# Layer 1's output bias in the folded values, four powers at once, and gathered tiles added ahead of the sums

## The chip, the cores and the metric

The kernel runs on one core of one Trainium2 chip. The metric is the device time of one execution, in microseconds (us), the median of several runs. TensorE multiplies matrices, VectorE and ScalarE work element by element, GpSimd does so too and issues the gathers, and SyncE issues plain transfers.

## The reference

The input x has 4 sequences of 512 tokens with 256 channels; a context has 64 keys with 192 channels for each sequence. Four blocks follow each other, each added to x through a gate:

```
x = x + tanh(g_xattn[0]) * attention0(layernorm(x), context)
x = x + tanh(g_ffn[0])   * experts(layernorm(x))        # top 2 of 8
x = x + tanh(g_xattn[1]) * attention1(layernorm(x), context)
x = x + tanh(g_ffn[1])   * network(layernorm(x))
```

attention1 has 16 heads of 64 channels, a softmax over the 64 keys, and ends in out @ w_out + b_out. All is float32. The change is in attention1 and around it.

## The kernel before

**Tiles and stages.** The 2048 tokens are 16 tiles of 128, kept in SBUF as xres. The stages run one behind the other: attention of layer 0, the experts (whose rows are stored in DRAM by slot), the fold of layer 1's values, layer 1's attention, the last network. Each stage is a block in which every engine has its own queue, in program order, and waits on semaphores; a block begins when all engines have ended the one before.

**Three pieces for one product.** float32 operands are split into a high and a low part, and each product is three matmuls (high by high, low by high, high by low).

**The fold (fold, line 1200).** For each of 8 pairs of heads, TensorE projects the context to values (line 1304), ScalarE copies them block-diagonally (line 1256), and TensorE multiplies them by w_out (line 1314, `fold_values`). Keys and values are so folded that row h x 64 + k of the result holds what key k of head h adds to the output if its probability is 1. ScalarE stores this times the gate as the high part (line 1262), VectorE makes the low part (line 1280). Beside it GpSimd gathers two expert rows for each token of the tiles 0 to 10 (line 1243), and VectorE adds them, weighted, to xres (line 1287, `combine`). At the start VectorE also makes bos, the output bias b_out times the gate (line 1273).

**The attention (attend1, line 1326).** The loop is written out by hand: `turns` (line 1361) goes over i and calls the stages of each engine for tile i + d, in the order of the list. Within one turn i:
- TensorE: transposed probabilities of tile i-2, scores of tile i (12 matmuls), output of tile i-2 (24 matmuls, line 1404), transposed normalised tokens of tile i+2.
- ScalarE: high parts, the exponential of tile i-1, the copy of the scores of tile i.
- GpSimd (line 1465): `normalise` multiplies the exponentials of tile i-1 by their reciprocals (line 1441, waits for recd, set by the sums), `centre` subtracts the maxima from the scores of tile i (line 1445), `rstd` is a power for the layer norm of tile i+3 (line 1437), `bias` adds bos to xres of tile i (line 1451), `rstd_mlp` is a power for the last network's layer norm of tile i-4 (line 1455), and `gather` starts gather number i+1 (line 1463). Gathers 0 to 9 are the two expert rows of tiles 11 to 15, into two buffers.
- VectorE (line 1530): `residual` of tile i-3 (line 1507, waits for the output and for the bias), low parts (lines 1486, 1498), `layer_norm` of tile i+2 (line 1482), `sums` of the exponentials of tile i-1 and their reciprocals (lines 1490, 1492), `maxima` of the scores of tile i (line 1502), `combine` number i (line 1526, waits for gather i), `stats` for the layer norm of tile i+3 (lines 1474 to 1478), and `stats_mlp` (lines 1512 to 1518) for the last network's layer norm of tile i-3.

Turns run from -3 to 18 on VectorE. The exponentials, sums and maxima of a tile are 128x1024 elements, an added row is 128x256.

Of the kernel before, what the change touches and what calls it, by code (L numbers as in the profile page):

```python
# [13 lines left out]
ALU = mybir.AluOpType  # L14
# [8 lines left out]
P = 128  # L23
B, S, C = 4, 512, 256
# [3 lines left out]
TILES = NTOK // P  # L28
# [8 lines left out]
EPS = 1e-5  # L37
# [1120 lines left out]
def attention1(nc, c, second, ys_dram, ys_stored, xres, gates, mhalf, slots, wsel, mv1, rs1):  # L1158


    with ExitStack() as keep:
        def sbuf(name, shape, dt=F32):
            return keep.enter_context(nc.sbuf_tensor(f"a1_{name}", shape, dt))

        bos = sbuf("bo_scaled", [P, C])
        bh, bl = (sbuf(f"b_{s}", [P, B, PAIRS, C], F32R) for s in ("hi", "lo"))
        fold(nc, c, second, ys_dram, ys_stored, xres, gates, slots, wsel, bh, bl, bos)
        attend1(nc, c, xres, mhalf, second.keys_hi, second.keys_lo, bh, bl, bos, mv1, rs1, ys_dram, slots, wsel)


class SecondWeights:
# [25 lines left out]
            eng.dma_start(wide[:, js, :], w.rearrange("(j p) c -> p j c", p=P)[:, js, :]).then_inc(self.wide_in[h], 16)  # L1197


def fold(nc, c, second, ys_dram, ys_stored, xres, gates, slots, wsel, fh, fl, bos):  # L1200


    with ExitStack() as ctx:
# [7 lines left out]
        yg = sbuf("gathered", [P, DEPTH, TOPK, C])  # L1211
        wide = sbuf("wide", [P, PAIRS, C])
        th = sbuf("projected", [P, 2, B * P])
        ps_kv = ctx.enter_context(nc.psum_tensor("foldv_ps_kv", [P, 2, 512], F32))
        ps_f = ctx.enter_context(nc.psum_tensor("foldv_ps_f", [P, 2, 2, 512], F32))
        g_in = [sem(f"gathered{n}") for n in range(DEPTH)]
# [13 lines left out]
        with nc.Block() as block:  # L1230
# [38 lines left out]
            @block.vector  # L1269
            def _(dve):  # L1270
                for p in range(2):
                    dve.memset(th[:, p], 0.0).then_inc(cleared, 1)
                dve.tensor_scalar(bos[:], c("bout1"), gates[:, 1:2], None, ALU.mult)

                def folded_low(j):
                    for m in range(2):
                        dve.wait_ge(fhi, 2 * j + m + 1)
                        src, dst = folded(fl, j, m)
                        _, hi = folded(fh, j, m)
                        dve.scalar_tensor_tensor(out=dst, in0=src, scalar=gates[:, 1:2], in1=hi.bitcast(F32),  # L1280
                                                 op0=ALU.mult, op1=ALU.subtract).then_inc(flo, 1)

                def combine(t, n):
                    dve.wait_ge(g_in[t % DEPTH], 16 * TOPK * (t // DEPTH + 1))
                    if n:
                        dve.wait_ge(comb, TOPK * t + 1)
                    dve.scalar_tensor_tensor(out=xres[:, t, :], in0=yg[:, t % DEPTH, n, :], scalar=wsel[:, n, t:t + 1],
                                             in1=xres[:, t, :], op0=ALU.mult, op1=ALU.add).then_inc(comb, 1)

                for j in range(PAIRS):  # L1290
                    for t in range(j * COMBINED_FIRST // PAIRS, (j + 1) * COMBINED_FIRST // PAIRS):
                        for n in range(TOPK):
                            combine(t, n)
                    folded_low(j)

            @block.tensor
            def _(pe):
# [9 lines left out]
                def fold_values(j):  # L1307
                    p = j % 2
                    pe.wait_ge(second.wide_in[j * 2 // PAIRS], 32)
                    pe.wait_ge(kvd, 2 * (j + 1))  # L1310
                    if j >= 2:
                        pe.wait_ge(flo, 2 * (j - 1))
                    for b in range(B):
                        mm = nc.tensor.matmul(ps_f[:, p, b // 2, (b % 2) * C:(b % 2 + 1) * C], th[:, p, b * P:(b + 1) * P], wide[:, j, :], start=True, stop=True)
                        if b % 2:
                            mm.then_inc(f_ready, 1)

# [5 lines left out]
                        project(j + 2)  # L1323


def attend1(nc, c, xres, mhalf, ah, al, bh, bl, bos, mv1, rs1, ys_dram, slots, wsel):
    with ExitStack() as ctx:
        def sbuf(name, shape, dt=F32):
            return ctx.enter_context(nc.sbuf_tensor(f"att1_{name}", shape, dt))
# [4 lines left out]
        def bank(name, *n):  # L1334
# [1 line left out]

        st, mv = sbuf("ln_stats", [P, 2, 6]), sbuf("ln_mean_var", [P, 2, 2])
        ve, rs = sbuf("ln_var_eps", [P, 2]), sbuf("ln_rstd", [P, 2])
        st2, ve2 = sbuf("mlp_ln_stats", [P, 2, 6]), sbuf("mlp_ln_var_eps", [P, 2])
        xn = sbuf("xn", [P, 2, C])  # L1340
        xh, xl = sbuf("xt_hi", [P, 2, C], F32R), sbuf("xt_lo", [P, 2, C], F32R)
        sc = sbuf("scores", [P, 2, HK])
# [5 lines left out]
        ps_s, ps_p = bank("ps_scores", 2, 2), bank("ps_pt", 2)  # L1348
        ps_x, ps_y = bank("ps_xt", 1), bank("ps_y", 1)
        (xt_ready, s_ready, pt_ready, y_ready, xhi, phi, expd, lnve, lnrs, lndone, xlo, maxd, cent, sumd, recd, plo,  # L1350
         resd, xbias, normd, copied, st2d, ve2d, rs2d) = (sem(n) for n in (
             "xt_ready", "scores_ready", "pt_ready", "y_ready", "xt_hi_done", "pt_hi_done", "exp_done", "ln_ve_done", "ln_rstd_done", "ln_done", "xt_lo_done", "max_done", "centred", "sum_done", "recip_done",
             "pt_lo_done", "residual_done", "bias_added", "probs_normed", "scores_copied", "mlp_ln_stats_done", "mlp_ln_ve_done", "mlp_ln_rstd_done"))

        def wide(a):
            return a.rearrange("p (h o) -> p h o", o=1).broadcast_to([P, H, KV])
# [10 lines left out]
        with nc.Block() as block:  # L1367
# [66 lines left out]
            def _(pool):  # L1434
# [9 lines left out]
                    pool.wait_ge(maxd, t + 1)  # L1444
                    pool.tensor_tensor(heads(sc[:, p, :]), heads(sc[:, p, :]), wide(mx[:, p, :]), ALU.subtract).then_inc(cent, 1)  # L1445

                def bias(t, p):
                    pool.wait_ge(s_ready, t + 1)
                    pool.wait_ge(lnrs, 1)
                    xt = xres[:, t:t + 1, :].rearrange("p o c -> p (o c)")  # L1450
                    pool.tensor_tensor(xt, xt, bos[:], ALU.add).then_inc(xbias, 1)

                def rstd_mlp(t, p):
                    pool.wait_ge(ve2d, t + 1)
                    pool.tensor_tensor(rs1[:, t:t + 1], ve2[:, p:p + 1], mhalf[:], ALU.pow).then_inc(rs2d, 1)

                def gather(g, p):

                    t, n = COMBINED_FIRST + g // TOPK, g % TOPK
                    if g < GATHERS:  # L1460
                        if g >= TOPK:
                            pool.wait_ge(comb, g - TOPK + 1)
                        pool.indirect_dma_start(yg[:, n, :], None, ys_dram,
                                                bass.IndirectOffsetOnAxis(ap=slots[:, n, t:t + 1], axis=0)).then_inc(g_in[n], 16)
                turns(((normalise, -1), (centre, 0), (rstd, 3), (bias, 0), (rstd_mlp, -4), (gather, 1)), -3, TILES + 4)

            @block.vector
            def _(dve):
# [34 lines left out]

                def residual(t, p):
                    dve.wait_ge(y_ready, t + 1)
                    dve.wait_ge(xbias, t + 1)
                    dve.tensor_tensor(tile_of(t), ps_y[:, 0, 0:C], tile_of(t), ALU.add).then_inc(resd, 1)

                def stats_mlp(t, p):

                    dve.wait_ge(resd, t + 1)
                    dve.bn_stats(st2[:, p, :], xres[:, t, :]).then_inc(st2d, 1)
                    dve.wait_ge(st2d, 2 * t + 1)
                    dve.bn_aggr(mv1[:, t, :], st2[:, p, :]).then_inc(st2d, 1)
                    if t > 1:
                        dve.wait_ge(rs2d, t - 1)
                    dve.wait_ge(st2d, 2 * t + 2)
                    dve.tensor_scalar(ve2[:, p:p + 1], mv1[:, t, 1:2], EPS, None, ALU.add).then_inc(ve2d, 1)

                def combine(g, p):  # L1520
                    t, n = COMBINED_FIRST + g // TOPK, g % TOPK
                    if g < GATHERS:
# [4 lines left out]
                                                 in1=xres[:, t, :], op0=ALU.mult, op1=ALU.add).then_inc(comb, 1)  # L1527
                        if g + 1 == GATHERS:
                            dve.wait_ge(comb, GATHERS)
                turns(((residual, -3), (x_low, 1), (probs_low, -2), (layer_norm, 2), (sums, -1), (maxima, 0), (combine, 0), (stats, 3), (stats_mlp, -3)),  # L1530
                      -3, TILES + 3)


# [295 lines left out]
```

## Time and profile before

| | |
|---|---|
| median of 3 runs | 534.58 us (534.29 to 536.43) |
| the profiled execution | 529.7 us |
| its span, first to last instruction | 527.7 us |
| TensorE busy | 445.6 us, 84% of the span |
| VectorE busy | 334.6 us, 63% |
| GpSimd busy | 296.3 us, 56% |
| ScalarE busy | 276.1 us, 52% |
| mean granted clock of TensorE | 0.922 of full speed |

Times in the profile count from the start of the span. Busy shares are a mean over stages that have different limits, so a stretch has to be looked at by itself. In the rows further down PE is TensorE, PEld its weight loads, DVE VectorE, ACT ScalarE, POOL GpSimd, and a row in order of time has its start, its duration, engine and line, operation, names and shapes, and in brackets how long the engine stood idle before it and what ended that.

### The profile page before, as it was taken

The numbers are of one execution on the slowest core, as the hardware profiler recorded it, in microseconds if no ns is written. First come the engines' busy times: TensorE is split into PE (matmuls) and PEld (weight loads), VectorE is DVE, ScalarE is ACT, GpSimd is POOL, SyncE is SP. The second block draws the span as 40 slices with busy tenths as digits, with TensorE's granted clock in tenths as the row PEclk, the third lists the DMA queues.
The fourth block names the chain that finished last, engine by engine and source line by source line (L and its number), as shares of the span: only waits on it lengthen the run. The fifth ranks groups of instructions, "written<-read, shape, count | busy, mean of one in ns | idle before, by whom it ended". The sixth has DMA issues, their size and how long they took to land. (4 is left out here: it accounts for less than half of the span.)

```text
span 527.7 us, 8433 instructions
## 1 busy us (share of the span) xinstructions
PE 445.6 (84%) x2606; PEld 371.8 (70%) x2607; DVE 334.6 (63%) x802; ACT 276.1 (52%) x593; POOL 296.3 (56%) x300
## 2 busy tenths in 40 slices
PE   6288999999869969999999677359999999847885
PEld 4176999998766558888888566249877799734543
DVE  4756888887548324444444257568999998751764
ACT  2146788777737335665556337144554455413872
POOL 3216888869730123566665375268898787723210
PEclk9588999999959889999999987679999999986998
DMA  8990000000020043333333432000000000000112
GB/s 264 322 256 1 11 21 22 21 21 22 31 96 5 20 90 103 108 103 105 103 99 90 144 105 70 23 19 20 21 11 21 12 1 1 2 20 0 39 42 80
DMA packets 27587, 33.55 MB, mean 64 GB/s; under 512 B 3040, under 2 KB 22944, under 8 KB 27552
## 3 DMA queue, kind: packets, MB, share of 16 engines
q1 hardware_dynamic: 21984, 21.57, 12.8%
q0 software_dynamic: 3456, 9.44, 6.4%
q10 hardware_dynamic: 2112, 2.10, 1.3%
q8 instruction: 19, 0.31, 0.2%
q14 instruction: 16, 0.13, 0.1%
HBM read 23.66 MB, written 9.44 MB: 63 GB/s over the span
## 5 line engine op out<-in xcount | busy, mean ns | idle before, releaser
L1045 POOL DMA_INDIRECT ffn_gathered_tile<-normed_tokens,ffn_token_of_slot x38 | 36.5, 961 | 48.2 <-PE moe_ps_xt L1060 47.9
L1150 DVE TENSOR_TENSOR moe_at_lo<-moe_ps_at,moe_at_hi 128x256 fp32r<-128x256 f32 x40 | 17.0, 425 | 47.3 <-ACT moe_at_hi L1122 47.3
L287 POOL TENSOR_TENSOR a_scores<-a_scores,a_score_max 128x1024 f32<-128x1024 f32 x16 | 30.5, 1906 | 27.5 <-DVE a_score_max L525 27.4
L1404 PE MATMUL att_ps_y<-a_b_hi,att_pt_hi 128*128 128x256 f32 x128 | 36.9, 288 | 3.5 <-DVE att_pt_lo L1498 3.4
L1094 PE MATMUL moe_ps_h<-ffn_w_hi,moe_xt_hi 128*128 x80 | 38.9, 487 | 0.8 <-DVE moe_xt_lo L1146 0.8
L1441 POOL TENSOR_TENSOR att_scores<-att_scores,att_recip 128x1024 f32<-128x1024 f32 x16 | 30.4, 1901 | 16.3 <-DVE att_recip L1492 16.3
L1132 ACT COPY moe_expert_tile<-moe_ps_y 128x256 f32<-128x256 f32 x40 | 14.9, 374 | 41.7 <-issue 33.7
L1404 PE MATMUL att_ps_y<-a_b_lo,att_pt_hi 128*128 128x256 f32 x128 | 36.1, 282 | 0.0
L1404 PE MATMUL att_ps_y<-a_b_hi,att_pt_lo 128*128 128x256 f32 x128 | 36.0, 282 | 0.0
L1445 POOL TENSOR_TENSOR att_scores<-att_scores,att_score_max 128x1024 f32<-128x1024 f32 x16 | 32.2, 2014 | 5.3 <-DVE att_score_max L1502 5.3
L1094 PE MATMUL moe_ps_h<-ffn_w_hi,moe_xt_lo 128*128 x80 | 32.0, 400 | 0.0
L700 PEld LDWEIGHTS a_ps_o<-a_blockv,a_pt 128*128 128x128 f32 x256 | 29.8, 192 | 3.1 <-ACT a_pt L402 3.1
L700 PE MATMUL a_ps_o<-a_blockv,a_pt 128*128 128x34 f32 x256 | 30.3, 274 | 2.0 <-ACT a_pt L402 1.4
L1094 PE MATMUL moe_ps_h<-ffn_w_lo,moe_xt_hi 128*128 x80 | 31.9, 399 | 0.0
L301 POOL TENSOR_TENSOR ffn_w_lo<-ffn_w_lo,ffn_w_hi 128x512 fp32r<-128x512 f32 (+1 forms) x32 | 31.6, 1008 | 0.0
L1243 POOL DMA_INDIRECT foldv_gathered<-expert_out,slots x22 | 21.2, 965 | 16.2 <-SPq L1230 5.6
L1404 PEld LDWEIGHTS att_ps_y<-a_b_hi,att_pt_hi 128*128 128x128 f32 x128 | 24.1, 188 | 6.6 <-DVE att_pt_lo L1498 6.3
L1386 PE MATMUL att_ps_scores<-a_keys_hi,att_xt_hi 128*128 128x512 f32 x64 | 27.8, 434 | 0.0
L1050 POOL TENSOR_TENSOR a_keys_lo<-a_keys_raw,a_keys_hi 128x256 fp32r<-128x256 f32 x32 | 23.7, 741 | 6.3 <-ACT a_keys_hi L1137 5.6
L1426 ACT CAST att_pt_hi<-att_ps_pt 128x512 fp32r<-128x512 f32 x32 | 17.3, 590 | 17.4 <-PE att_ps_pt L1373 17.0
L1386 PE MATMUL att_ps_scores<-a_keys_hi,att_xt_lo 128*128 128x512 f32 x64 | 26.2, 409 | 0.0
L1386 PE MATMUL att_ps_scores<-a_keys_lo,att_xt_hi 128*128 128x512 f32 x64 | 26.1, 408 | 0.0
(273 smaller groups left out, 1495.6 us busy)
## 6 DMA issues: line engine op xcount, KB each, us to landing
expert_out<-moe_expert_tile SPq DMA_DIRECT2D x40, 128.0 KB
ffn_w_lo<-in_w SPq DMA_DIRECT2D x8, 512.0 KB
xres<-in_x ACTq DMA_DIRECT2D x4, 512.0 KB, 8.2
ffn_w_lo<-in_w SPq DMA_DIRECT2D x8, 256.0 KB
normed_tokens<-a_xn SPq DMA_DIRECT2D x16, 128.0 KB, 1.7
out<-xres SPq DMA_DIRECT2D x8, 256.0 KB, 2.2
foldk_wide<-in_wqt SPq DMA_DIRECT2D x2, 512.0 KB, 3.5
foldv_wide<-in_wo SPq DMA_DIRECT2D x2, 512.0 KB, 3.9
```

Source lines behind the costliest of these rows:

```text
L287: pool.tensor_tensor(heads(sc[:, p, :]), heads(sc[:, p, :]), wide(mx[:, t % 2, :], KV), ALU.subtract).then_inc(cent, 1)
L301: pool.tensor_tensor(lo[:, n, :], lo[:, n, :].bitcast(F32), hi[:, n, :].bitcast(F32), ALU.subtract)
L700: mm = nc.tensor.matmul(ps_o[:, j * PW:(j + 1) * PW], pt[:, j * P:(j + 1) * P], vb[:, t // TPB, j, :], start=True, stop=True)
L1045: pool.indirect_dma_start(xg[:, j % 2, :], None, xn_dram, bass.IndirectOffsetOnAxis(ap=token[:, j:j + 1], axis=0)).then_inc(x_in[j % 2], 16)
L1050: pool.tensor_tensor(part(second.keys_lo, n), part(second.keys_raw, n), part(second.keys_hi, n).bitcast(F32), ALU.subtract)
L1094: mm = nc.tensor.matmul(ps_h[:, p, :], l, r, start=(n == 0), stop=(n == KC * PASSES - 1))
L1243: pool.indirect_dma_start(yg[:, t % DEPTH, n, :], None, ys_dram, bass.IndirectOffsetOnAxis(ap=slots[:, n, t:t + 1], axis=0)).then_inc(g_in ...
L1386: mm = nc.tensor.matmul(ps_s[:, p, half, :], l, r, start=(n == 0), stop=(n == KC * PASSES - 1))
L1404: mm = nc.tensor.matmul(ps_y[:, 0, 0:C], l, r, start=(n == 0), stop=(n == PAIRS * PASSES - 1))
L1426: act.copy(ph[:, half * 512:(half + 1) * 512], ps_p[:, half, :]).then_inc(phi, 1)
L1441: pool.tensor_tensor(heads(sc[:, p, :]), heads(sc[:, p, :]), wide(rc[:, p, :]), ALU.mult).then_inc(normd, 1)
L1445: pool.tensor_tensor(heads(sc[:, p, :]), heads(sc[:, p, :]), wide(mx[:, p, :]), ALU.subtract).then_inc(cent, 1)
```

## The change

1. b_out no longer has a tile of its own. While pair 0 is folded, each of its four products gets one more matmul, of a single row of 0.5 with b_out, so every one of the 128 rows of pair 0 holds half of b_out. The probabilities of two heads sum to 2, so the output gets b_out once. The bias stage on GpSimd, its semaphore and the residual's wait for it are gone.
2. The power for the last network's layer norm is taken once for four tiles (128x4) instead of for each tile, and so is the addition of epsilon ahead of it.
3. In VectorE's list `combine` moves from behind `maxima` to in front of `sums`.

```diff
@@ fold
-        dve.tensor_scalar(bos[:], c("bout1"), gates[:, 1:2], None, ALU.mult)
+        half_row = sbuf("half_row", [1, P])
+        dve.memset(half_row[:], 0.5).then_inc(cleared, 1)
...
+                    if j == 0:
+                        pe.wait_ge(cleared, 3)
                     if j >= 2:
                         pe.wait_ge(flo, 2 * (j - 1))
                     for b in range(B):
-                        mm = nc.tensor.matmul(ps_f[:, p, b // 2, (b % 2) * C:(b % 2 + 1) * C], th[:, p, b * P:(b + 1) * P], wide[:, j, :], start=True, stop=True)
+                        out = ps_f[:, p, b // 2, (b % 2) * C:(b % 2 + 1) * C]
+                        mm = nc.tensor.matmul(out, th[:, p, b * P:(b + 1) * P], wide[:, j, :], start=True, stop=(j > 0))
+                        if j == 0:
+                            mm = nc.tensor.matmul(out, half_row[:], c("bout1")[0:1, :], start=False, stop=True)
                         if b % 2:
                             mm.then_inc(f_ready, 1)
@@ attend1
-        st2, ve2 = sbuf("mlp_ln_stats", [P, 2, 6]), sbuf("mlp_ln_var_eps", [P, 2])
+        st2, ve2 = sbuf("mlp_ln_stats", [P, 2, 6]), sbuf("mlp_ln_var_eps", [P, TPB])
...
-                def bias(t, p):
-                    pool.wait_ge(s_ready, t + 1)
-                    pool.wait_ge(lnrs, 1)
-                    xt = xres[:, t:t + 1, :].rearrange("p o c -> p (o c)")
-                    pool.tensor_tensor(xt, xt, bos[:], ALU.add).then_inc(xbias, 1)
-
                 def rstd_mlp(t, p):
-                    pool.wait_ge(ve2d, t + 1)
-                    pool.tensor_tensor(rs1[:, t:t + 1], ve2[:, p:p + 1], mhalf[:], ALU.pow).then_inc(rs2d, 1)
+                    if t % TPB == TPB - 1:
+                        pool.wait_ge(ve2d, t // TPB + 1)
+                        pool.tensor_tensor(rs1[:, t + 1 - TPB:t + 1], ve2[:], mhalf[:].broadcast_to([P, TPB]), ALU.pow).then_inc(rs2d, 1)
...
-                turns(((normalise, -1), (centre, 0), (rstd, 3), (bias, 0), (rstd_mlp, -4), (gather, 1)), -3, TILES + 4)
+                turns(((normalise, -1), (centre, 0), (rstd, 3), (rstd_mlp, -4), (gather, 1)), -3, TILES + 4)
...
                 def residual(t, p):
                     dve.wait_ge(y_ready, t + 1)
-                    dve.wait_ge(xbias, t + 1)
...
                 def stats_mlp(t, p):
...
-                    if t > 1:
-                        dve.wait_ge(rs2d, t - 1)
-                    dve.wait_ge(st2d, 2 * t + 2)
-                    dve.tensor_scalar(ve2[:, p:p + 1], mv1[:, t, 1:2], EPS, None, ALU.add).then_inc(ve2d, 1)
+                    if t % TPB == TPB - 1:
+                        dve.wait_ge(st2d, 2 * t + 2)
+                        if t >= TPB:
+                            dve.wait_ge(rs2d, t // TPB)
+                        dve.tensor_scalar(ve2[:], mv1[:, t + 1 - TPB:t + 1, 1], EPS, None, ALU.add).then_inc(ve2d, 1)
...
-                turns(((residual, -3), (x_low, 1), (probs_low, -2), (layer_norm, 2), (sums, -1), (maxima, 0), (combine, 0), (stats, 3), (stats_mlp, -3)),
+                turns(((residual, -3), (x_low, 1), (probs_low, -2), (layer_norm, 2), (combine, 0), (sums, -1), (maxima, 0), (stats, 3), (stats_mlp, -3)),
                       -3, TILES + 3)
```

## Rows read from the trace of the kernel before

**Rows 1.** Stretches of 7 us in the attention loop, busy time by engine

```profile
core 0: us, PE busy (x) PEld busy (x) DVE busy (x) ACT busy (x) POOL busy (x), PEclk, DMA share, GB/s
402.00:409.00 7.00, 6.30 (x44) 5.35 (x43) 6.67 (x16) 3.01 (x5) 5.80 (x6) 1.00 0.07 19
444.00:451.00 7.00, 7.00 (x48) 6.36 (x47) 5.53 (x10) 3.67 (x5) 5.49 (x6) 1.00 0.00 1
```

**Rows 2.** VectorE in order of time, turns 9 to 11

```profile
410.44 1.21 DVE L1490 TENSOR_REDUCE att_exp_sum<-att_scores 128x16 f32<-128x1024 f32 x1
411.69 0.25 DVE L1492 RECIPROCAL att_recip<-att_exp_sum 128x16 f32<-128x16 f32 x1
...
413.19 1.02 DVE L1526 SCALAR_TENSOR_TENSOR xres<-att_gathered,wsel,xres 128x256 f32<-128x256 f32 x1 [0.17 <-DMA att_gathered<-expert_out,slots]
...
418.11 1.21 DVE L1490 TENSOR_REDUCE att_exp_sum<-att_scores 128x16 f32<-128x1024 f32 x1
...
424.76 1.21 DVE L1490 TENSOR_REDUCE att_exp_sum<-att_scores 128x16 f32<-128x1024 f32 x1
```

**Rows 3.** VectorE in order of time, turns 0 and 1

```profile
346.67 0.48 DVE L1526 SCALAR_TENSOR_TENSOR xres<-att_gathered,wsel,xres 128x256 f32<-128x256 f32 x1
347.06 0.42 DVE L1474 BATCH_NORM_STATS2 att_ln_stats<-xres 128x6 f32<-128x256 f32 x1
...
350.20 1.21 DVE L1490 TENSOR_REDUCE att_exp_sum<-att_scores 128x16 f32<-128x1024 f32 x1
```

**Rows 4.** Line 1526, the addition of a gathered row: durations and what it waited for

```profile
L1526 DVE SCALAR_TENSOR_TENSOR xres<-att_gathered,wsel,xres x10: 476/838/1277, 346.7 to 413.2; 128x256 f32<-128x256 f32 x10
...
  DMA att_gathered<-expert_out,slots: 1.7, 6
```

**Rows 5.** GpSimd in order of time, turns 9 and 10

```profile
410.36 1.06 POOL L1463 DMA_INDIRECT att_gathered<-expert_out,slots  x1 [0.18 <-issue]
412.03 1.90 POOL L1441 TENSOR_TENSOR att_scores<-att_scores,att_recip 128x1024 f32<-128x1024 f32 x1 [0.61 <-DVE att_recip L1492]
413.89 2.08 POOL L1445 TENSOR_TENSOR att_scores<-att_scores,att_score_max 128x1024 f32<-128x1024 f32 x1
415.94 0.56 POOL L1437 TENSOR_TENSOR att_ln_rstd<-att_ln_var_eps,mhalf 128x1 f32<-128x1 f32 x1
416.48 0.73 POOL L1451 TENSOR_TENSOR xres<-xres,a_bo_scaled 128x256 f32<-128x256 f32 x1
417.18 0.55 POOL L1455 TENSOR_TENSOR mlp_rstd<-att_mlp_ln_var_eps,mhalf 128x1 f32<-128x1 f32 x1
...
421.56 1.91 POOL L1445 TENSOR_TENSOR att_scores<-att_scores,att_score_max 128x1024 f32<-128x1024 f32 x1
423.42 0.55 POOL L1437 TENSOR_TENSOR att_ln_rstd<-att_ln_var_eps,mhalf 128x1 f32<-128x1 f32 x1
```

**Rows 6.** Line 1463, the gathers: from start to landing

```profile
DMA to landing us min/median/max: 2.8/2.9/3.8
```

**Rows 7.** Line 277, the same power four wide in layer 0

```profile
L277 POOL TENSOR_TENSOR a_ln_rstd<-a_ln_var_eps,mhalf x4: 1007/1013/1032, 7.8 to 19.8; 128x4 f32<-128x4 f32 x4
```

**Rows 8.** GpSimd in order of time, turn 0

```profile
348.87 0.56 POOL L1437 TENSOR_TENSOR att_ln_rstd<-att_ln_var_eps,mhalf 128x1 f32<-128x1 f32 x1
```

**Rows 9.** TensorE in order of time, the first fold

```profile
301.16 2.48 PE L1314 MATMUL foldv_ps_f<-foldv_wide,foldv_projected 128*128 128x256 f32 x8 [1.93 <-DMA foldv_wide<-in_wo]
```

**Rows 10.** ScalarE in order of time, middle of the fold

```profile
313.22 0.69 ACT L1262 ACTIVATE a_b_hi<-foldv_ps_f,gates 128x512 fp32r<-128x512 f32 x1 [3.49 <-PE foldv_ps_f L1314]
```

**Rows 11.** VectorE in order of time, end of the fold

```profile
332.63 1.07 DVE L1287 SCALAR_TENSOR_TENSOR xres<-foldv_gathered,wsel,xres 128x256 f32<-128x256 f32 x2 [1.21 <-DMA foldv_gathered<-expert_out,slots]
```

**Rows 12.** One stretch of the fold, busy time by engine

```profile
308.00:313.00 5.00, 5.00 (x25) 4.39 (x24) 2.97 (x6) 0.89 (x3) 3.93 (x4) 1.00 0.35 105
```

**Rows 13.** GpSimd in order of time, end of the attention loop

```profile
468.62 0.55 POOL L1455 TENSOR_TENSOR mlp_rstd<-att_mlp_ln_var_eps,mhalf 128x1 f32<-128x1 f32 x1 [3.20 <-DVE att_mlp_ln_var_eps L1518]
```

**Rows 14.** VectorE in order of time, start of the last network

```profile
470.35 1.74 DVE L1647 TENSOR_SCALAR mlp_xn<-xres,mlp_mean_var,mlp_rstd 128x256 f32<-128x256 f32 x4 [1.80 <-PEq L1367]
```

**Rows 15.** One stretch of turns 1 and 2, busy time by engine

```profile
352.00:354.00 2.00, 0.26 (x1) 0.27 (x2) 1.65 (x3) 0.00 (x0) 2.00 (x2) 0.50 0.21 64
```

More of the change, by code:

```diff
@@ L1163, in sbuf @@
             return keep.enter_context(nc.sbuf_tensor(f"a1_{name}", shape, dt))
-        bos = sbuf("bo_scaled", [P, C])
         bh, bl = (sbuf(f"b_{s}", [P, B, PAIRS, C], F32R) for s in ("hi", "lo"))
-        fold(nc, c, second, ys_dram, ys_stored, xres, gates, slots, wsel, bh, bl, bos)
-        attend1(nc, c, xres, mhalf, second.keys_hi, second.keys_lo, bh, bl, bos, mv1, rs1, ys_dram, slots, wsel)
+        fold(nc, c, second, ys_dram, ys_stored, xres, gates, slots, wsel, bh, bl)
+        attend1(nc, c, xres, mhalf, second.keys_hi, second.keys_lo, bh, bl, mv1, rs1, ys_dram, slots, wsel)
 class SecondWeights:
@@ L1197, in load_wide, with fold @@
             eng.dma_start(wide[:, js, :], w.rearrange("(j p) c -> p j c", p=P)[:, js, :]).then_inc(self.wide_in[h], 16)
-def fold(nc, c, second, ys_dram, ys_stored, xres, gates, slots, wsel, fh, fl, bos):
+def fold(nc, c, second, ys_dram, ys_stored, xres, gates, slots, wsel, fh, fl):
     with ExitStack() as ctx:
@@ L1323, in _, with attend1 @@
                         project(j + 2)
-def attend1(nc, c, xres, mhalf, ah, al, bh, bl, bos, mv1, rs1, ys_dram, slots, wsel):
+def attend1(nc, c, xres, mhalf, ah, al, bh, bl, mv1, rs1, ys_dram, slots, wsel):
     with ExitStack() as ctx:
@@ L1350, in attend1 @@
         (xt_ready, s_ready, pt_ready, y_ready, xhi, phi, expd, lnve, lnrs, lndone, xlo, maxd, cent, sumd, recd, plo,
-         resd, xbias, normd, copied, st2d, ve2d, rs2d) = (sem(n) for n in (
+         resd, normd, copied, st2d, ve2d, rs2d) = (sem(n) for n in (
              "xt_ready", "scores_ready", "pt_ready", "y_ready", "xt_hi_done", "pt_hi_done", "exp_done", "ln_ve_done", "ln_rstd_done", "ln_done", "xt_lo_done", "max_done", "centred", "sum_done", "recip_done",
-             "pt_lo_done", "residual_done", "bias_added", "probs_normed", "scores_copied", "mlp_ln_stats_done", "mlp_ln_ve_done", "mlp_ln_rstd_done"))
+             "pt_lo_done", "residual_done", "probs_normed", "scores_copied", "mlp_ln_stats_done", "mlp_ln_ve_done", "mlp_ln_rstd_done"))
         def wide(a):
```

## The prediction

> **What bounds the kernel now.** The busy share by engine comes first: TensorE leads with 84%, but that is a mean over stages. The change touches three places: the end of the fold of layer 1's values (about 298 to 335 us), layer 1's attention (about 335 to 469 us) and the hand-over to the last network. So I read the stretches next. In 444 to 451 us TensorE is busy all 7.00 us and VectorE 5.53; in 402 to 409 us, where gathered tiles are still being added, VectorE has 6.67 of 7 and TensorE 6.30 [rows 1]. The first ten turns of the attention loop are VectorE's, the last ones TensorE's.
>
> How long a turn is can be read between two starts of the sums (line 1490). From turn 1 to turn 9 it takes 410.44 - 350.20 = 60.24 us, eight turns of 7.53 [rows 2, 3]. The next one is 418.11 - 410.44 = 7.67, and the first turn without an addition is 424.76 - 418.11 = 6.65 [rows 2]. So an added tile costs a turn about 1.0 us.
>
> Why 1.0, when the addition takes 0.48 in turn 0 [rows 3]? Its ten executions run from 476 to 1277 ns, median 838 [rows 4]. In turn 9 it starts at 413.19 and takes 1.02, that is to 414.21, and GpSimd's multiplication by the reciprocals started at 412.03 and held its engine to 413.93 [rows 2, 5]. The addition (two operands in SBUF) finishes only 0.28 us after that multiplication. It also waited for its gather: 0.17 us in that turn, 1.7 us over six turns [rows 2, 4].
>
> **Who waits for whom.** GpSimd's turn is: multiply by reciprocals (waits for the sums), subtract the maxima, a power, the bias, a power, and last the gather for the next turn's addition [rows 5]. A gather lands 2.8 to 3.8 us after it starts, median 2.9 [rows 6]: the one of 410.36 is what the addition at 413.19 waited for, 2.83 later [rows 2, 5]. In the kernel before the addition stands behind sums and maxima in VectorE's queue, so the 2.75 us from 410.44 to 413.19 lie over the landing [rows 2].
>
> **The addition in front of the sums.** Now sums(i-1) stands behind combine(i); the multiplication on GpSimd waits for sums(i-1); gather(i+1) is last in that same GpSimd turn; and combine(i+1) waits for its landing. Behind the waiting addition stand all of VectorE's sums, maxima, statistics and residuals, and behind the sums all of GpSimd's queue. That closes a ring with nothing parallel in it. Its length, from start to start:
> addition to the next VectorE instruction 347.06 - 346.67 = 0.39 [rows 3]; sums to reciprocal 1.25 and reciprocal to multiplication 0.34 (410.44, 411.69, 412.03) [rows 2, 5]; multiplication to subtraction 1.86 [rows 5]; subtraction to power 1.86, by the turn without an addition (421.56 to 423.42), as the 2.05 of the other turns has the addition's collision in it [rows 5]; power 0.54 and 0.18 of issue before the gather [rows 5]; landing 2.9 [rows 6]. Sum 9.32, rounded to 9.3. With the shortest landing it is 9.2.
> VectorE's other work in a turn is 7.67 less about 1.2 for the addition and its wait, 6.5, so it fits inside the ring, and so does TensorE's 6.8 (6.30 of 7, over a turn of 7.5) [rows 1]. The maxima, done before the addition at 413.19, are ready under 2.75 us after the sums start, and GpSimd asks for them after 1.25 + 0.34 + 1.86 = 3.45.
>
> In turn 7 the four-wide power of tiles 0 to 3 stands ahead of the gather. Layer 0 has that shape: 1007 to 1032 ns for 128x4 [rows 7]. That is +1.0 once. The same operation of tiles 4 to 7 comes in turn 11, where no gather is left.
>
> Turn by turn: in turn 0 GpSimd's power starts at 348.87 [rows 8], perhaps 0.15 earlier without the collision; 0.72 later the gather starts, at 349.4, and lands at 352.3. Sums(0) then start at 352.7 instead of 350.20: **+2.5**. The eight turns up to sums(8) take 8 x 9.3 + 1.0 = 75.4 instead of 60.24: **+15.2**. The ninth has no addition any more: 6.65 instead of 7.67, **-1.0**. Together +16.7.
>
> **The bias inside the folded values.** It takes sixteen additions of 0.73 us off GpSimd (416.48 to 417.21) [rows 5]. GpSimd waits for the reciprocals in every turn anyway, so by itself that is worth nothing; inside the ring it is already counted, since no bias stands ahead of the gather. What it adds is four TensorE matmuls of one row for pair 0. Their cost has no row. From above: four full matmuls there take 2.48 us (eight records) [rows 9], so at most 2.4; from below 0, if the later stall on ScalarE ends at a time of its own. That stall is real: the fifth scaled copy waited 3.49 us to 313.22 though TensorE had made its input [rows 10]. VectorE's last additions there start at 332.63, behind a gather [rows 11], and all of that chain stands behind ScalarE. TensorE leads in the first pairs, and the extra 2 us push its later work toward 308 to 313 us, where its clock is full [rows 12], so I take **+1.5**. The scaled bias row that VectorE no longer makes, and the memset of 0.5, fall in its idle time before the first gather lands: 0. TensorE's new wait for that memset ends before the one it has there now, for the weights' transfer [rows 9]: 0.
>
> **Powers four at once.** Instead of four of 0.55, one of 1.0; VectorE's wait for it comes four tiles later and costs 0: 1.2 us less GpSimd work per four tiles, hidden, as GpSimd waits. VectorE drops three of four additions of epsilon with their waits, some 0.3 us of a turn; only the one or two late turns that VectorE bounds can use it: **-0.3** (bounds 0 and -1). At the end it costs: the last power starts at 468.62, is the last thing GpSimd does, and the last network starts 1.7 us after it [rows 13, 14]; 1.0 instead of 0.55 is **+0.5**.
>
> **Sum.** 16.7 + 1.5 - 0.3 + 0.5 = +18.4 us. The profiled execution took 529.7 (span 527.7), 4.9 below the median of the three runs, 534.58. I add the difference to the median: **553.0 us**.
>
> **A rule against the change.** The gather of the new ring starts 6.4 us into it, and VectorE's normalisation (line 1482) of 0.40 us would come at about 7.0, in the middle of the descriptors' writing. In this trace the landings spread from 2.8 to 3.8 [rows 6]. The Trainium skill, page "SBUF - State Buffer", section "SBUF: two separate sides", says that a GpSimd-issued DMA cannot write its descriptors while VectorE runs a two-port operation, and goes on only after it. By that rule each ring would be up to 0.4 longer, some 3 us in all; no row here separates it, and the sum goes by the median landing.
>
> **Rivals.**
> (a) The landing is slower in the new place. If every one takes 3.5, as between the median and the slowest one [rows 6], eight rings gain 0.6 each: +4.8, 558 us. For it: a second transfer or VectorE operation beside it can be in the way each time, since the ring repeats in the same phase. Against: six of ten additions waited for landings near 2.8. Chance 0.12.
> (b) The clock falls. TensorE would idle about 2.5 us in each ring, and in 352 to 354 us, where it was busy for 0.26 of 2 us, its clock stood at 0.50 (1.2 of 2.4 GHz) [rows 15]. At half speed its 6.8 us of work become up to 13.6, longer than the ring; but a busy TensorE is granted full speed again, so it would cost some of the turns 1 to 2 us: 556 to 563. Chance 0.08.
> (c) The other side: the gather is there already when VectorE asks. Then only the gain is left: ten additions at 0.48 instead of 8.3 us in sum give 3.5 back, their waits 1.7, and the blocked normalisation and subtraction 1 to 2 more; less 2.0 for fold and end that is about -5, 530 us. It decides at 2.9 us of lead of the gather over the addition. The lock rule of the same page of the Trainium skill speaks for that gain. Against it stands the order of the queues: the gather is issued behind the subtraction of its turn, 6.4 us into the ring, and VectorE reaches the next addition at about 7.3, so the lead is 0.9, not 2.9. Chance 0.04.
> (d) Nothing to measure, because the ring's loss is recovered in the TensorE-bound turns: they have no slack to give (7.00 of 7), so 535 us has 0.02.
> The forecast's own mechanism, a ring of 9.1 to 9.6 us, has 0.74.
>
> **How the numbers follow.** The own range: rings of 9.1 and 9.6 (-1.6, +2.4), the fold 0 to 2.4, the powers -0.7 to +0.3, gives 549 to 557. The median of other runs can sit 1 to 2 us off. With (a) and part of (b): 547 to 560. A change of 0.5% is 2.7 us, about what can be told from none. Slower by more than that: 0.74 + 0.12 + 0.08 = 0.94; same 0.02; faster 0.04.
>
> **What would show it.** Turn length between sums 9.3 instead of 7.5 up to turn 9, and 6.6 after; the addition at 0.48 in all ten turns, each preceded by about 2 us of waiting for its gather; sums(9) at about 436; the first fold's matmuls twice as many; the last power of 1.0 us. Wrong would be: additions that wait for nothing, or turns under 8 us.

## The result, and the profile after

The changed kernel takes 557.46 us (median of 10 runs, 553.38 to 562.18) and the kernel before 534.84 (10 runs, 531.75 to 538.74); the ratio is 1.0397, with a 95% interval of 1.0351 to 1.0444. It is slower by 22.6 us; the forecast said 18.4. Some executions of every kernel, whatever its text, run one or two per cent longer than the rest: the ratios, and the medians in the section on the experiments, leave them out, and the profiled execution of powers_only (540.21 us) was one of them. The profiled execution took 557.98 us. The page of the profile, its span and the line of TensorE:

```profile
span 556.2 us, 8367 instructions
...
PE 458.9 (83%) x2614; PEld 381.1 (69%) x2615; DVE 332.1 (60%) x790; ACT 275.9 (50%) x593; POOL 278.3 (50%) x272
```

**The ring is there.** VectorE in order of time, turns 2 and 3:

```profile
369.22 0.49 DVE L1526 SCALAR_TENSOR_TENSOR xres<-att_gathered,wsel,xres 128x256 f32<-128x256 f32 x1 [1.72 <-DMA att_gathered<-expert_out,slots]
369.62 1.21 DVE L1490 TENSOR_REDUCE att_exp_sum<-att_scores 128x16 f32<-128x1024 f32 x1
370.87 0.25 DVE L1492 RECIPROCAL att_recip<-att_exp_sum 128x16 f32<-128x16 f32 x1
...
378.51 0.48 DVE L1526 SCALAR_TENSOR_TENSOR xres<-att_gathered,wsel,xres 128x256 f32<-128x256 f32 x1 [2.42 <-DMA att_gathered<-expert_out,slots]
378.91 1.21 DVE L1490 TENSOR_REDUCE att_exp_sum<-att_scores 128x16 f32<-128x1024 f32 x1
```

GpSimd in the same turn:

```profile
371.21 1.90 POOL L1446 TENSOR_TENSOR att_scores<-att_scores,att_recip 128x1024 f32<-128x1024 f32 x1 [3.81 <-DVE att_recip L1492]
373.08 1.90 POOL L1450 TENSOR_TENSOR att_scores<-att_scores,att_score_max 128x1024 f32<-128x1024 f32 x1
374.94 0.56 POOL L1442 TENSOR_TENSOR att_ln_rstd<-att_ln_var_eps,mhalf 128x1 f32<-128x1 f32 x1
375.68 1.02 POOL L1463 DMA_INDIRECT att_gathered<-expert_out,slots  x1 [0.18 <-issue]
```

From sums to sums it is 378.91 - 369.62 = 9.29 us, where the sum in the prediction gave 9.32. Every link can be read off: 0.40 from addition to sums, 1.25 and 0.34 to the multiplication at 371.21, 1.87 to the subtraction, 1.86 to the power, 0.74 to the gather at 375.68, and 2.83 to the addition at 378.51, which VectorE waited 2.42 us for. [rows 2, 5] are the same lines before, with a turn of 7.67.

The additions and what they waited for, to be held against [rows 4], and the landings, against [rows 6]:

```profile
L1526 DVE SCALAR_TENSOR_TENSOR xres<-att_gathered,wsel,xres x10: 483/485/487, 351.6 to 436.1; 128x256 f32<-128x256 f32 x10
...
  DMA att_gathered<-expert_out,slots: 23.0, 10
```

```profile
DMA to landing us min/median/max: 2.7/2.8/3.2
```

All ten now take 0.48 us, so the collision is gone (median 0.84 before), but they wait 23.0 us in sum instead of 1.7.

**The four-wide power** stands ahead of the gather in turn 7 and takes its 1.0 us, against 0.55 for one tile [rows 5]; turn 7 is 10.26 us long. GpSimd in order of time:

```profile
422.41 1.02 POOL L1455 TENSOR_TENSOR mlp_rstd<-att_mlp_ln_var_eps,mhalf 128x4 f32<-128x4 f32 x1
423.61 1.05 POOL L1463 DMA_INDIRECT att_gathered<-expert_out,slots  x1 [0.18 <-issue]
```

**Turns 6 and 8** are longer than the others, 9.73 and 9.76 us. GpSimd and VectorE there:

```profile
412.89 1.02 POOL L1463 DMA_INDIRECT att_gathered<-expert_out,slots  x1 [0.18 <-issue]
416.16 0.48 DVE L1526 SCALAR_TENSOR_TENSOR xres<-att_gathered,wsel,xres 128x256 f32<-128x256 f32 x1 [1.78 <-DMA att_gathered<-expert_out,slots]
432.88 1.02 POOL L1463 DMA_INDIRECT att_gathered<-expert_out,slots  x1 [0.18 <-issue]
436.06 0.48 DVE L1526 SCALAR_TENSOR_TENSOR xres<-att_gathered,wsel,xres 128x256 f32<-128x256 f32 x1 [2.77 <-DMA att_gathered<-expert_out,slots]
```

Both gathers start 6.06 us after their turn's sums (406.83 and 426.82), as in turn 2, but the additions follow 3.27 and 3.18 us later instead of 2.83. So it is the landing that was slower; why, no run shows.

**The fold grew more than forecast.** From the memset of the projected values to attention's first statistics on VectorE it took 335.34 - 297.40 = 37.9 us before and 342.75 - 298.42 = 44.3 now. TensorE and its weight loads in order of time, in the first eight products (two records each, alternating 128 rows and one row):

```profile
303.59 1.15 PE L1319 MATMUL foldv_ps_f<-cst,foldv_half_row 1*128 1x256 f32 x2
304.67 1.22 PE L1317 MATMUL foldv_ps_f<-foldv_wide,foldv_projected 128*128 128x256 f32 x2
305.82 1.22 PE L1319 MATMUL foldv_ps_f<-cst,foldv_half_row 1*128 1x256 f32 x2
```

```profile
304.67 0.50 PEld L1317 LDWEIGHTS foldv_ps_f<-foldv_wide,foldv_projected 128*128 128x128 f32 x2 [0.65 <-issue]
305.82 0.50 PEld L1319 LDWEIGHTS foldv_ps_f<-cst,foldv_half_row 1*128 1x128 f32 x2 [0.65 <-issue]
```

A product comes every 1.15 us. Four of them took 2.48 us before, 0.57 from start to start [rows 9]. Each weight load is preceded by 0.65 us in which the loader idles without a releaser: it is no longer done beside the product ahead of it. Later ScalarE stalls as it did before [rows 10], here further on:

```profile
331.30 0.69 ACT L1262 ACTIVATE a_b_hi<-foldv_ps_f,gates 128x512 fp32r<-128x512 f32 x1 [2.13 <-issue]
335.57 0.76 ACT L1256 COPY foldv_projected<-foldv_ps_kv 64x256 f32<-64x256 f32 x2 [3.59 <-remote]
```

**The clock.** Busy time by engine in four stretches; the granted clock is the number ahead of the DMA share:

```profile
core 0: us, PE busy (x) PEld busy (x) DVE busy (x) ACT busy (x) POOL busy (x), PEclk, DMA share, GB/s
307.00:312.00 5.00, 5.00 (x10) 2.40 (x10) 0.75 (x1) 1.01 (x2) 2.13 (x3) 0.50 0.29 89
369.30:378.60 9.30, 9.11 (x64) 8.24 (x63) 6.01 (x13) 4.54 (x6) 5.31 (x4) 1.00 0.05 14
436.10:443.70 7.60, 4.81 (x24) 4.19 (x23) 6.51 (x15) 2.50 (x4) 4.29 (x3) 0.78 0.00 1
492.00:496.00 4.00, 4.00 (x23) 3.79 (x22) 0.00 (x0) 0.00 (x0) 0.00 (x0) 0.65 0.00 0
```

In 307 to 312 us, among the row products, it stands at 0.50 (1.2 GHz); before, 308 to 313 had 1.00 [rows 12]. The kernel before had a fall there too, a shorter one: 0.50 in 303 to 305 us, 1.00 again from 307. In the ring it is mostly 1.00, but in turns 3, 7 and 9, each time after TensorE had stood idle for 2 to 3 us, it falls for some microseconds (means of 0.82, 0.83 and 0.76 over these turns; the third is in 436 to 444), and again at the end of the loop.

**Where the 28.3 us between the two profiled executions went** (557.98 - 529.70; the one of before lies at the low end of its runs, so by medians it is 22.6), each from the starts of the same instruction in both traces: ahead of the fold +1.0, fold +6.4, loop until the first sums +2.7, the eight turns of the ring +16.0 (76.25 instead of 60.24), turn 9 -0.6, turn 10 +1.7, turns 11 to 15 +0.1, tail of the loop +2.0, the last network -0.8, outside the span -0.2.

### The profile page after: what moved, and what is told of

Its sections match the earlier page's. It is cut to its first block and busy times, and to the rows that moved or that the text cites. A ratio compares the mean times of both kernels' runs of the same rounds, so it can differ in the third digit from the quotient of the medians.

```text
span 556.2 us, 8367 instructions
## 1 busy us (share of the span) xinstructions
PE 458.9 (83%) x2614; PEld 381.1 (69%) x2615; DVE 332.1 (60%) x790; ACT 275.9 (50%) x593; POOL 278.3 (50%) x272
## 3 DMA queue, kind: packets, MB, share of 16 engines
q1 hardware_dynamic: 21984, 21.57, 12.4%
## 5 line engine op out<-in xcount | busy, mean ns | idle before, releaser
L287 POOL TENSOR_TENSOR a_scores<-a_scores,a_score_max 128x1024 f32<-128x1024 f32 x16 | 30.5, 1906 | 28.3 <-DVE a_score_max L525 28.2
L1094 PE MATMUL moe_ps_h<-ffn_w_hi,moe_xt_hi 128*128 x80 | 38.9, 486 | 0.8 <-DVE moe_xt_lo L1146 0.8
L1378 PE MATMUL att_ps_pt<-cst,att_scores 128*128 128x128 f32 x128 | 20.7, 314 | 22.1 <-POOL att_scores L1446 22.0
L1378 PEld LDWEIGHTS att_ps_pt<-cst,att_scores 128*128 128x128 f32 x128 | 16.7, 161 | 24.8 <-POOL att_scores L1446 24.7
L1450 POOL TENSOR_TENSOR att_scores<-att_scores,att_score_max 128x1024 f32<-128x1024 f32 x16 | 30.4, 1899 | 5.7 <-DVE att_score_max L1502 5.7
L1391 PE MATMUL att_ps_scores<-a_keys_hi,att_xt_hi 128*128 128x512 f32 x64 | 29.4, 460 | 0.0
L1317 PE MATMUL foldv_ps_f<-foldv_wide,foldv_projected 128*128 128x256 f32 x64 | 21.2, 478 | 8.9 <-ACT foldv_projected L1256 6.2
```

What stands on the lines that cost most here:

```text
L1094: mm = nc.tensor.matmul(ps_h[:, p, :], l, r, start=(n == 0), stop=(n == KC * PASSES - 1))
L1317: mm = nc.tensor.matmul(out, th[:, p, b * P:(b + 1) * P], wide[:, j, :], start=True, stop=(j > 0))
L1378: mm = nc.tensor.transpose(ps_p[:, j // 4, (j % 4) * P:(j % 4 + 1) * P], sc[:, p, j * P:(j + 1) * P], c("ident"))
L1391: mm = nc.tensor.matmul(ps_s[:, p, half, :], l, r, start=(n == 0), stop=(n == KC * PASSES - 1))
```

## The experiments

All times of stages below are worked out from starts in each run's profiled execution: the fold as above; eight turns from the first to the ninth start of the sums; the tail from the last sums to the start of the last network, 0.1 us ahead of its first instruction on VectorE; the loop from its first statistics to that same moment. The stages of a row are from one execution.

| kernel | fold | eight turns | turns 9, 10 | tail | loop | ratio to before (95%) |
|---|---|---|---|---|---|---|
| before | 37.9 | 60.2 | 7.67, 6.65 | 12.4 | 134.9 | 1 |
| the change | 44.3 | 76.3 | 7.08, 8.36 | 14.4 | 156.8 | 1.0397 (1.0351 to 1.0444) |
| combine_only | 38.8 | 83.1 | 7.13, 7.89 | 13.9 | 163.8 | 1.0506 (1.0432 to 1.058) |
| powers_only | 38.8 | 61.2 | 7.35, 7.47 | 12.8 | 137.6 | 0.9988 (0.994 to 1.0036) |
| bias_only | 40.7 | 60.2 | 9.49, 6.47 | 12.4 | 136.7 | 1.003 (0.9987 to 1.0073) |
| gather_first | 40.6 | 57.1 | 6.49, 7.47 | 12.8 | 131.7 | 0.9994 (0.9943 to 1.0046) |
| bias_full_height | 38.0 | 60.1 | 7.63, 6.48 | 12.4 | 134.6 | 0.9884 (0.9798 to 0.997) |
| bias_paired | 38.5 | 60.0 | 7.63, 6.48 | 12.4 | 134.3 | one run |
| warm_gap | 42.7 | 76.6 | 6.48, 7.48 | 12.8 | 154.5 | 1.0386 (1.0323 to 1.045) |
| gather_first_full_height | 37.9 | 57.1 | 6.48, 7.48 | 12.8 | 131.9 | 0.9856 (0.9807 to 0.9904) |
| gather_first_only | 39.0 | 60.1 | 7.67, 6.64 | 12.4 | 134.6 | 0.9965 (0.9916 to 1.0014) |
| moved_and_gather_first | 39.0 | 58.9 | 6.64, 6.86 | 13.9 | 133.9 | 0.9949 (0.9899 to 1.0) |
| best_single_powers | 38.9 | 57.0 | 6.56, 6.90 | 12.4 | 130.3 | 0.9904 (0.9858 to 0.9949) |

### combine_only: the moved addition alone

```diff
-  ... (layer_norm, 2), (sums, -1), (maxima, 0), (combine, 0), (stats, 3), ...
+  ... (layer_norm, 2), (combine, 0), (sums, -1), (maxima, 0), (stats, 3), ...
```

> Theory ring (addition, sums, GpSimd's whole turn, gather, landing, addition): here the bias (0.70 us) and the single powers (0.54 us from turn 4 on) still stand ahead of the gather, so the ring is 10.0 and then 10.5 us against 9.3 in the whole change. Nine of them instead of turns of 7.5, plus 3.2 in turn 1, less 1.0 at the end: +23 to +26 us over the kernel before, slower than the whole change although less is changed. Rival, the moved addition costs its 17 us whatever stands in GpSimd's queue: +17 us and turns of 9.3.

Measured: 560.18 us against 532.20, +28 us (+27 by the ratio), a little above the 23 to 26 expected. GpSimd in turn 5, and VectorE's turns:

```profile
399.62 0.72 POOL L1451 TENSOR_TENSOR xres<-xres,a_bo_scaled 128x256 f32<-128x256 f32 x1
400.31 0.60 POOL L1455 TENSOR_TENSOR mlp_rstd<-att_mlp_ln_var_eps,mhalf 128x1 f32<-128x1 f32 x1
401.09 1.02 POOL L1463 DMA_INDIRECT att_gathered<-expert_out,slots  x1 [0.18 <-issue]
```

```profile
393.77 1.21 DVE L1490 TENSOR_REDUCE att_exp_sum<-att_scores 128x16 f32<-128x1024 f32 x1
...
403.92 0.48 DVE L1526 SCALAR_TENSOR_TENSOR xres<-att_gathered,wsel,xres 128x256 f32<-128x256 f32 x1 [3.42 <-DMA att_gathered<-expert_out,slots]
404.32 1.21 DVE L1490 TENSOR_REDUCE att_exp_sum<-att_scores 128x16 f32<-128x1024 f32 x1
```

Bias and power stand ahead of the gather, and the turn is 404.32 - 393.77 = 10.55 us. Less was changed than in the whole change, and it costs more: the length of GpSimd's queue ahead of the gather goes into the turn one to one. The rival (17 us whatever stands there) falls.

### powers_only and bias_only

```diff
 # powers_only: of the change, only rstd_mlp, ve2 and stats_mlp
 # bias_only: of the change, only the row products and the removed bias stage
```

> Only the powers four at once. Theory: +0.5 us at the end of the attention loop (the last power takes 1.0 instead of 0.55) and nothing elsewhere: 0 to +1. Rival, the four-wide addition of epsilon on VectorE (1.0 to 1.4 us in the changed kernel, against 0.15 for one tile) blocks a VectorE-bound turn each time: turns 6 and 10 about 1 us longer, +1 to +2.5.

> Only the bias inside the folded values; addition and powers as before. Theory switch (each change between a product with 128 rows and one with a single row leaves the weight load exposed): the four first products take about 8.6 us instead of 2.3, and the fold ends 5 to 6.5 us later; the attention loop is as before or up to 1 us shorter. In all +4.5 to +6.5. Rival, the fold's lateness in the changed kernel was that run's stall on ScalarE and not the row products: +1.5 or less.

Measured: neither differs from before (both intervals hold 1). The stages show small prices. With four powers at once the tail is 0.4 longer, as forecast, and turn 10 takes 7.47 instead of 6.65. In that turn the four-wide addition of epsilon on VectorE took 1.40 us. Here it is in the changed kernel:

```profile
L1518 DVE TENSOR_SCALAR att_mlp_ln_var_eps<-mlp_mean_var x4: 171/1001/1426, 410.8 to 497.2; 128x4 f32<-128x4 f32 x4
```

171 ns where GpSimd is idle, and 1.40, 0.60 and 1.43 us beside a GpSimd operation; the one-wide form never took more than 0.16. So the rival of powers_only has a true mechanism, and only its sum is too small to measure. There is a second price that neither expectation named: turn 8 of powers_only took 9.26 us instead of 7.55. The four-wide power stood ahead of its gather, which started at 412.49; the addition waited 0.92 us for it to 415.32, then lay beside GpSimd's work and took 2.31. bias_only's fold was 40.7 us, 1.7 to 2.8 over the kernels without row products (37.9 to 39.0), below the 5 to 6.5 that I expected: the products are as slow as in the changed kernel, but part of it is covered. Its turn 9 took 9.49 us in the same way, with an addition that waited 1.2 us for a gather that landed late and then took 1.86; nothing stood ahead of that gather, and why it was late is not shown.

### gather_first: the whole change, with the gather first in GpSimd's turn

```diff
-  turns(((normalise, -1), (centre, 0), (rstd, 3), (rstd_mlp, -4), (gather, 1)), -3, TILES + 4)
+  turns(((gather, 1), (normalise, -1), (centre, 0), (rstd, 3), (rstd_mlp, -4)), -3, TILES + 4)
```

> The whole change, but the gather stands first in GpSimd's turn, ahead of the multiplication. Theory ring: the gather then starts as soon as GpSimd has ended its last turn, while it waits for the reciprocals, and lands 4 us or more ahead of the addition; no addition waits, it takes 0.48, and turns are 6.7 to 7.0 us. Against the whole change -20 to -24 us, so +1 to +4 over the kernel before, all of it the fold's. Rival, the addition in front of the sums costs by its place in VectorE's queue: turns stay over 8 us.

Measured: 530.98 us against 532.20. The ratio is 0.9994 where the whole change has 1.0397, some 21 us less. GpSimd in order of time, and the additions:

```profile
372.57 1.02 POOL L1463 DMA_INDIRECT att_gathered<-expert_out,slots  x1 [0.18 <-issue]
374.88 1.90 POOL L1446 TENSOR_TENSOR att_scores<-att_scores,att_recip 128x1024 f32<-128x1024 f32 x1 [1.29 <-DVE att_recip L1492]
```

```profile
L1526 DVE SCALAR_TENSOR_TENSOR xres<-att_gathered,wsel,xres x10: 471/478/486, 344.3 to 407.9; 128x256 f32<-128x256 f32 x10
...
  DMA att_gathered<-expert_out,slots: 1.3, 1
```

The gather is issued while GpSimd waits for the reciprocals, and nine of ten additions wait for nothing. Turns 1 to 8 are 6.8 to 7.9. One place in a list undoes the ring's whole loss: it was not the addition's place that cost, but its place together with the gather's.

### gather_first_only and moved_and_gather_first: whose gain is it

```diff
 # gather_first_only: before, with (gather, 1) first in GpSimd's turn
 # moved_and_gather_first: the same, and (combine, 0) in front of (sums, -1)
```

> The kernel before with the gather first in GpSimd's turn; the addition stays behind the maxima. It tells whose gain it is. Theory: the waits for the landing go (1.7 us in ten turns), but the addition still collides with GpSimd's multiplication (up to 1.28 us each, and now about that each time, as it starts without waiting): turns of 7.4 to 7.6, 0 to -1.5 us. Rival, the collision does not matter and the early gather is the whole gain: turns of 6.8 to 7.1, -4 us or more.

> The kernel before with the gather first and the addition in front of the sums; bias on GpSimd and single powers as before. Theory: with no ring the bias and the powers on GpSimd lie in its idle time, turns are as in gather_first (6.8 to 7.1), the loop 2.5 to 4 us shorter than before, and no fold and no last power are longer: -2.5 to -4 us, about as good as gather_first_full_height. Rival, GpSimd with 1.9 + 1.9 + 0.6 + 0.7 + 0.5 + 1.2 = 6.8 us of work a turn becomes the bound: turns of 7.3 or more, -1 us or nothing.

Measured with the gather first and the addition behind the maxima: eight turns of 60.1 us, before 60.2. The additions:

```profile
L1526 DVE SCALAR_TENSOR_TENSOR xres<-att_gathered,wsel,xres x10: 476/1274/1280, 348.0 to 414.1; 128x256 f32<-128x256 f32 x10
```

No addition waits for its gather any more, and the median grows from 0.84 to 1.27 us: what was a wait for the landing is now a wait for the end of GpSimd's multiplication. Two causes stood behind each other, and taking away the first alone gives nothing. In turn 7 the addition starts at 398.65 and takes 1.28, to 399.93; the multiplication had started first, at 397.75, and took 1.90, to 399.65. The Trainium skill, page "SBUF — State Buffer", section "SBUF: two separate sides", says that VectorE operations with two inputs in SBUF and GpSimd operations that read SBUF need the same pair of ports, that the one that starts first has it for its whole length, and that the other is blocked. These times agree. With the addition in front of the sums as well the eight turns take 58.9, and the rival is partly right: with bias and powers on GpSimd turns 3 to 8 are 7.05 to 7.20 us, 0.3 longer than most of those in gather_first (6.76 to 6.91, and 7.86 in turn 6 with its four-wide epsilon).

### bias_full_height and bias_paired: what makes the row products slow

```diff
-  half_row = sbuf("half_row", [1, P]);  memset 0.5
-  matmul(out, half_row[:], c("bout1")[0:1, :], ...)
+  half_row = sbuf("half_row", [P, P]);  memset 0.5 / P
+  matmul(out, half_row[:], c("bout1"), ...)
 # bias_paired: one row as in the change, order data, row, row, data, data, row, row, data
```

> As bias_only, but the row product has all 128 rows: weights of 0.5 / 128 and b_out from all partitions, so no product changes the number of rows. Theory switch: a product there costs 0.43 to 0.57 us instead of 0.63 to 1.15, the first eight take 3.5 to 5 us instead of 7.6 to 8.6, the clock stays up, and the fold takes 38.5 to 39.5 us (bias_only 40.7, before 37.9). Rival, the four added products cost by themselves: 7 us or more for the eight, a fold of 40.5 or more.

> As bias_only, but in the order data, row, row, data, data, row, row, data: four changes of the number of rows among the eight products instead of seven, and none on the way out. Theory switch: each change avoided saves 0.2 (full clock) to 0.3 us (half clock), so the eight take 5.5 to 7 us against 7.6 to 8.6. Rival, changes cost nothing and the clock alone makes the products slow: as long as in bias_only.

TensorE in bias_full_height, then in bias_paired:

```profile
301.93 0.59 PE L1319 MATMUL foldv_ps_f<-cst,foldv_half_row 128*128 128x256 f32 x2
302.36 0.59 PE L1317 MATMUL foldv_ps_f<-foldv_wide,foldv_projected 128*128 128x256 f32 x2
```

```profile
309.24 1.12 PE L1321 MATMUL foldv_ps_f<-cst,foldv_half_row 1*128 1x256 f32 x4
310.30 1.47 PE L1321 MATMUL foldv_ps_f<-foldv_wide,foldv_projected 128*128 128x256 f32 x4
```

With 128 rows a product comes every 0.43 us and the eight take 304.95 - 301.39 = 3.6 us instead of 8.6; the fold is as long as before. The rival falls. In bias_paired the eight take 6.1 us (308.61 to 314.71), between the two: two products of the same height in a row are 0.43 us apart at full clock, and each change costs about 0.2 more (309.24 - 308.61 = 0.63, as in bias_only, 300.67 to 301.30). At a clock of 0.50 the step of a change is 1.15 and that of an equal pair 0.86. So it is the change between 128 rows and one row that costs, and at half the clock every step takes nearly twice as long. That the row products bring the clock down is not shown: in warm_gap it stood at 0.51 in 297 to 299 us, ahead of the first of them at 299.35. The added work itself costs nothing that can be seen. The ratio came out at 0.9884, from three executions and with a wide interval; no stage is shorter by more than 0.4 us and the profiled execution took 531.41 us, above the 529.70 of before, so no gain is shown.

### warm_gap: is part of it the clock

```diff
 def transpose_x(t, p):
     pe.wait_ge(lndone, t + 1)
+    if 3 <= t < 12:
+        for _ in range(16):
+            nc.tensor.matmul(ps_x[:, 0, C:2 * C], bh[:, 0, 0, 0:P], bh[:, 0, 0, :], start=True, stop=True)
```

> The whole change with 16 products of constant operands (their result is not used) in each turn 1 to 9, ahead of the transposed tokens, about 1.9 us of work in TensorE's idle time. Theory clock: TensorE's idle stretches sink under 1 us, the granted clock stays at 1.00 through the ring and turn 10, turn 10 takes 7.0 to 7.5 instead of 8.4, the ring stays at 9.3. In all -1 to -3 us against the whole change. Rival, turn 10 was long for another reason and the ring has slack for TensorE at either clock: no change, or up to +1.

Busy time by engine in two stretches of the last ring and turn 10:

```profile
core 0: us, PE busy (x) PEld busy (x) DVE busy (x) ACT busy (x) POOL busy (x), PEclk, DMA share, GB/s
427.00:437.00 10.00, 8.90 (x63) 8.14 (x63) 6.88 (x17) 3.52 (x5) 5.79 (x6) 1.00 0.05 15
437.00:445.00 8.00, 8.00 (x56) 7.43 (x57) 6.91 (x16) 4.14 (x7) 5.82 (x4) 1.00 0.00 1
```

The clock stays at 1.00, turns 9 and 10 take 6.48 and 7.48 instead of 7.08 and 8.36, the tail 12.8 instead of 14.4. The ring is as long as it was: 9.3 us, but for turns 7 (10.30) and 8 (9.50) and for turn 4 (10.35), whose gather took 3.88 us to land. The loop is 2.3 us shorter; in the total (1.0386 against 1.0397) that can't be told apart, as the intervals are wider. For the tail the ring is not the only way to a low clock: moved_and_gather_first has no ring, and its tail took 13.9 us, with a clock of 0.66 in 465 to 470 us.

### gather_first_full_height and best_single_powers

```diff
 # gather_first_full_height: gather_first and bias_full_height together
 # best_single_powers: the same, with the power and the addition of epsilon for one tile at a time
```

> gather_first with the row product of 128 rows: both costs of the change taken away, its gains kept. The attention loop as in gather_first, 3.2 us shorter than before; the fold 1 to 1.5 longer than before instead of 2.7. In all -1.5 to -2.5 us against the kernel before, 1.0 to 1.7 better than gather_first. If the fold's length is ruled by ScalarE's stalls instead, no better than gather_first (0 to -1).

> gather_first_full_height with single powers again. Theory: the last power takes 0.55 instead of 1.0, so the tail of the loop is 12.4 instead of 12.8, and turns 6 and 10 lose the long four-wide addition of epsilon (7.9 and 7.5 us instead of 6.5 to 6.8), so the loop is 1 to 2.5 us shorter in all. Rival: the single powers in each turn cost GpSimd and VectorE more than the four-wide ones at turns 7 and 11: no shorter.

Measured: 526.39 us against 532.37 for the first, ratio 0.9856 (0.9807 to 0.9904), 6 to 8 us less than the kernel before by the one or the other. The interval lies below 1, with a difference under 2%, and far below the change. The second has the shortest loop, 130.3 us, 1.6 less than the first (turns 9 and 10 0.5, tail 0.4, start and the others the rest); its ratio is 0.9904 (0.9858 to 0.9949), so which of the two is better is not settled. The expectation for the first (-1.5 to -2.5 us) was too small. The loop moved as expected, 3.0 us shorter; the fold was no longer than before, where 1 to 1.5 more was expected. What the total shows beyond these 3.0 us can't be placed: in its profiled execution (526.48 us) the stages ahead of the fold and behind the loop are as before, and 529.70 is what the profiled one of before took.

## Why the prediction was right, and where it was not

**The ring** was right, link by link: 9.29 measured, 9.32 forecast; the start of the loop +2.7 for +2.5; the eight turns +16.0 for +15.2, with 10.26 us in turn 7. The 0.8 us too few are the landings of turns 6 and 8, 3.27 and 3.18 us where the sum had 2.9 for all. combine_only and gather_first show the cause, by a longer and an opened ring. The sums(9), named for about 436 us, start at 443.66: the fold had grown 4.9 us more than its term, the stages ahead of it had taken 1.0 more, and start, turns and turn 9 together 1.4.

**The bias**: this term was mis-sized. I took +1.5 us with an upper bound of 2.4, from four full products of [rows 9]. The fold took 6.4 us more in the profiled execution; over the four kernels with one-row products in the change's order it took 40.6 to 44.3, over the five that add no product 37.9 to 39.0, so 3.4 us in the mean. The bound was wrong because it priced a one-row product like a full one; the price is in the change of height, and it is larger while the clock is low. What was said of the freed GpSimd work held on both sides: bias_only's eight turns take the same 60.2 us as before, and in the ring of combine_only the bias costs 0.7 us a turn, which the sum of 9.3 had left out rightly.

**The powers**: +0.5 at the end came as forecast (12.8 against 12.4). The -0.3 for late turns had the wrong sign: turn 10 took 0.8 longer (7.47 in powers_only, 6.65 before). The four-wide epsilon, priced like the one-wide form, took 1.40 us there, and taking it out of gather_first_full_height shortens turn 10 by 0.6 (7.48 to 6.90).

**Rival (b), the clock**, had 0.08 and came true in a milder form, beside the ring: turns 9 and 10 and the tail lost about 3.0 us together, which warm_gap gives back (0.60, 0.89 and 1.54, from one execution each). Inside the ring the low clock cost nothing: turn 3, at 0.82, took 9.23 us. I had looked only at whether TensorE fits into the ring and not at what a cold start costs the turns after it. That the tail's part comes from the ring is not shown, as moved_and_gather_first loses as much there without one.

**Rival (a)** did not occur in its size: landings were 2.7 to 3.2 us, not 3.5. The rule on descriptors of the Trainium skill ("SBUF — State Buffer", "SBUF: two separate sides"), named in the prediction, gave an estimate of up to 0.4 us a turn. The trace shows that in no more than two turns: where VectorE's normalisation lay beside the gather's start, additions followed 2.8 to 2.9 us after it in five turns and 3.2 to 3.3 in turns 6 and 8. In warm_gap, with the normalisation at the same distance from the gather's start in both, they followed after 2.85 and 2.93. So whether that rule is behind the two is not shown. **Rivals (c) and (d)** fell with the 23.0 us of waits.

Between 553.0 and 557.46 lie 4.5 us. The fold (3.4 in the mean where I took 1.5), the clock (3.0), the two landings (0.8) and turn 10's epsilon (0.8, with the 0.3 that I had taken off) would add up to 6.8; the medians can be off by about as much as is left over, so a closer division can't be made. The range worked out for the forecast's own mechanism, 549 to 557, ended 0.5 us below the measured median. It is the wider one, 547 to 560, widened for rivals (a) and (b), that holds it, and what lay beyond the sum was the fold, the clock and the two landings.

## What to carry to other kernels

Before moving a consumer ahead in its queue, follow the ring: consumer, what then waits behind it, the producer's whole queue, the transfer, the consumer. If its sum is longer than the turn, the move costs the difference in every turn. The remedy is then usually at the producer's end: issue the transfer at the point of its queue where the engine waits anyway. And where an instruction both waits and collides, take both away together: here the early gather alone gave nothing that can be measured, and the moved addition alone cost 28 us.

## What the runs showed of the hardware

- Changing between a float32 product of 128 rows and one of a single row costs about 0.2 us at full clock (0.63 from start to start instead of 0.43) and 0.3 at half clock (1.15 instead of 0.86); the weight load, which then starts after 0.65 us of idling, no longer lies beside the product ahead.
- A VectorE addition of a constant over 128x4 elements, all in SBUF, took 0.17 us alone and 0.60 to 1.43 beside a GpSimd operation in the changed kernel, while the same over 128x1 took 0.15 in any place.
- A power on GpSimd took 0.55 us over 128x1 and 1.02 over 128x4.
